# Causal attention of a small decoder: scores in halves of a step, on four row groups of TensorE

**Trace summary.** One profiled execution on the slowest core, in us unless ns is written; L12 is line 12 of the kernel. 1 busy time (PEld: TensorE's weight loads), 2 busy tenths in 40 slices (PEclk: granted clock), 3 DMA queues, 4 the chain that ended last, 5 costly groups with the idle time before them and its releaser, 6 DMA issues.

```text
span 516.1 us, 7421 instructions
## 1 busy us (share of the span) xinstructions
PE 420.5 (81%) x2834; PEld 250.5 (49%) x2834; DVE 263.3 (51%) x675; ACT 213.0 (41%) x405; POOL 96.8 (19%) x152
## 2 busy tenths in 40 slices
PE   0898684878895986789777699999999966795996
PEld 0546443554462554466574344354534553444636
DVE  3789968343635346125333586335423375763261
ACT  1695333456663654456233240334433523331120
POOL 3200537261361224001011360000000020010000
PEclk9999978989997999799989796579756997988899
DMA  8100000030000000000030000000000000000000
GB/s 311 42 0 1 2 0 1 1 122 1 1 1 0 2 1 2 0 3 1 1 138 0 1 1 1 0 1 1 1 0 1 2 1 1 0 1 11 10 0 22
DMA packets 4786, 8.90 MB, mean 17 GB/s; under 512 B 400, under 2 KB 3600, under 8 KB 4368
## 3 DMA queue, kind: packets, MB, share of 16 engines
q1 hardware_dynamic: 4752, 8.43, 4.8%
HBM read 7.90 MB, written 0.52 MB: 16 GB/s over the span
## 4 chain that ended last, share of the span: by engine, by line
PE 44%; DVE 8%; ACT 3%; issue 2%; POOL 1%; DVEq 0%; ACTq 0%
PE ps L850 4%; PE ps L829 3%; PE ps L710 3%; PE ps L831 2%; PE ps L735 2%; PE ps L752 2%; PE ps L670 2%; PE ps L708 2%; PE ps L584 2%; PE ps L733 1%; PE ps L687 1%; PE ps L703 1%; PE ps L759 1%; ACT regB L980 1%; PE ps L741 1%
## 5 line engine op out<-in xcount | busy, mean ns | idle before, releaser
L980 ACT ACTIVATE regA<-ps,shift,rnk 128x256 f32<-128x256 f32 x80 | 37.8, 572 | 27.6 <-PE ps L584 20.9
L1033 ACT ACTIVATE regA<-ps 128x512 f32<-128x512 f32 x48 | 27.8, 597 | 37.2 <-PE ps L735 34.2
L1488 POOL TENSOR_TENSOR rnk<-ssq,half 128x8 f32<-128x8 f32 x24 | 40.3, 1679 | 2.0
L1350 DVE TENSOR_REDUCE regA<-ps 128x2 f32<-128x512 f32 (+1 forms) x48 | 31.2, 687 | 17.0 <-PE ps L703 15.0
L1473 POOL TENSOR_SCALAR rtmp<-mv 128x2 f32<-128x2 f32 x24 | 5.5, 228 | 178.6 <-DVE mv L1101 178.1
L881 ACT ACTIVATE regA<-ps 128x256 f32<-128x256 f32 (+2 forms) x44 | 20.9, 502 | 31.3 <-PE ps L723 17.2
L457 PE MATMUL ps<-w_k,regB 128*128 128x128 f32 x96 | 17.2, 323 | 18.1 <-DVE regB L1170 17.4
L1069 ACT ACTIVATE regA<-ps 128x512 f32<-128x512 f32 x18 | 10.8, 597 | 48.8 <-PE ps L829 48.8
L584 PE MATMUL ps<-regA,regB 64*128 64x256 f32 x128 | 18.8, 411 | 14.2 <-ACT regA L881 3.4
L1163 DVE TENSOR_TENSOR regA<-ps,regA 128x256 f32<-128x256 f32 x16 | 6.8, 425 | 38.4 <-PE ps L467 38.1
L980 ACT ACTIVATE regB<-ps,shift,rnk 128x256 f32<-128x256 f32 x48 | 22.8, 578 | 8.7 <-PE ps L584 8.7
(11 more groups left out here) (289 smaller groups left out, 989.9 us busy)
## 6 DMA issues: line engine op xcount, KB each, us to landing
regB<-in_e SPq DMA_DIRECT2D x1, 1736.0 KB, 6.8
w_x<-in_xw SPq DMA_DIRECT2D x1, 1219.0 KB, 11.0
w_k<-in_k SPq DMA_DIRECT2D x1, 1157.0 KB, 6.5
regA<-in_h SPq DMA_DIRECT2D x1, 544.0 KB, 6.3
w_m<-in_m SPq DMA_DIRECT2D x1, 530.0 KB, 7.3
w_f<-in_f SPq DMA_DIRECT2D x1, 514.5 KB, 9.1
x<-in_x SPq DMA_DIRECT2D x1, 512.0 KB, 4.2
cx<-in_ctx SPq DMA_DIRECT2D x1, 512.0 KB, 8.5
```

Of the source, the lines that this page charges most:

```text
L980: last = act.activation(pT[n % XH][:, kt, :], scores[:, kt, :], ACT.Exp, bias=shift[:, 1:2], scale=rnk[:, kt // 2, 2 * b + kt % 2, n % XH: ...
L1033: act.activation(pT1[:, n % 3, part * 512:(part + 1) * 512], pbank(for_act, key), ACT.Exp, scale=1.0 / 11.3125)\
L1350: vec.tensor_reduce(dst, pbank(for_vec, key).rearrange("p (j k) -> p j k", j=heads), AX.X, ALU.max).then_inc(vec_free, 1)
L1488: pool.tensor_tensor(rnk[:, s, tile, :], ssq[:, s, tile, :], half[:, 0:XH], ALU.pow).then_inc(rnk_ready, 1)
```

**Old kernel.**

| | before |
|---|---|
| median of three runs | 521.52 us |
| profiled execution: time, span | 517.89 us, 516.1 us |
| TensorE matmuls busy | 420.5 us (81%) |
| TensorE weight loads busy | 250.5 us (49%) |
| VectorE busy | 263.3 us (51%) |
| ScalarE busy | 213.0 us (41%) |
| GpSimd busy | 96.8 us (19%) |
| granted TensorE clock, mean | 0.89 |

**Task.**

```python
x = x + _L1_attn_ref(_layernorm(x, axis=-1), L1_attn_qw, L1_attn_kw, L1_attn_vw, L1_attn_ow)
...
        Q = (x @ qw).reshape(batch, seq, n_heads, n_dim)     # 16 heads of 8
...
        score = Q @ jnp.swapaxes(K, -1, -2) / jnp.sqrt(jnp.float16(dim))
        score = score.astype(jnp.float32)
        mask = jnp.tril(jnp.ones((1, 1, seq, seq), dtype=jnp.float32))
        score = score - 10000000000.0 * (1.0 - mask)
        weights = jax.nn.softmax(score, axis=-1)
        attn = weights @ V.astype(jnp.float32)
        merged = jnp.transpose(attn, (0, 2, 1, 3)).reshape(batch, seq, dim)
        out = merged @ ow.astype(jnp.float32)
```

**Patch.** A step now takes the four heads of one block j, one in each row group g. A step has two halves (gp = 0 and 1). Each half fills two banks with row scores of step n and two with transposed scores of step n - 4, from complementary row groups: four mask matmuls of 256 columns, four score matmuls of up to 256, four of 128. One head's 384 columns lie in one bank, and VectorE and ScalarE read two neighbouring banks with one instruction when the pair does not wrap around the four. In a step `pv` and `back` come first, now two and three steps behind the columns.

```diff
--- before.py
+++ after.py
@@ -107,6 +107,14 @@
             b = uses.first + uses.number[key] % 4
             return ps[:, b * 512:b * 512 + n]
+
+        def two_banks(uses, first, second):
+
+            assert uses.number[second] == uses.number[first] + 1
+            b = uses.first + uses.number[first] % 4
+            if uses.number[first] % 4 < 3:
+                return [(ps[:, b * 512:(b + 2) * 512].rearrange("p (g n) -> p g n", g=2), slice(0, 2))]
+            return [(pbank(uses, key).unsqueeze(1), slice(k, k + 1)) for k, key in enumerate((first, second))]
         w_m, w_x, w_f = sb("w_m", [P, width(SPEC_M)]), sb("w_x", [P, width(SPEC_X)]), sb("w_f", [P, width(SPEC_F)])
@@ -224
...
-        mx = a.f32(B * 2 * 16).rearrange("p (b q i j) -> p b q i j", b=B, q=2, i=4)
+        mx = a.f32(B * 2 * 16).rearrange("p (b q j g) -> p b q j g", b=B, q=2, j=4)
...
-        pT1 = a.f32(3 * 1536).rearrange("p (v n) -> p v n", v=3)
+        pT1 = a.f32(3 * 1536).rearrange("p (v g n) -> p v g n", v=3, g=4)
@@ -349,23 +357,21 @@
             if step == "head":
                 UNIT[s, tile] = len(UNIT)
-        AORDER = [("row", 0, i) for i in range(4)] + [("stack", 0, 0)]
-        for n in range(4 * B + 4):
+        AORDER = [("scores", n, gp) for n in range(4) for gp in range(2)]
+        for n in range(4 * B + 5):
             b, i = n // 4, n % 4
-            if b + 1 < B:
-                AORDER.append(("row", b + 1, i))
+            if 0 <= n - 2 < 4 * B:
+                AORDER.append(("pv", (n - 2) // 4, (n - 2) % 4))
+            if 0 <= n - 3 < 4 * B:
+                AORDER.append(("back", (n - 3) // 4, (n - 3) % 4))
+            if n >= 8 and i == 0:
+                AORDER.append(("out", b - 2, 0))
+            if b < B and i == 0:
+                AORDER.append(("stack", b, 0))
             if b < B:
-                AORDER.append(("col", b, i))
-            if 0 <= n - 1 < 4 * B:
-                AORDER.append(("pv", (n - 1) // 4, (n - 1) % 4))
-            if 0 <= n - 2 < 4 * B:
-                AORDER.append(("back", (n - 2) // 4, (n - 2) % 4))
-            if b + 1 < B and i == 3:
-                AORDER.append(("stack", b + 1, 0))
-            if n >= 4 and i == 2:
+                AORDER += [("scores", n + 4, 0), ("scores", n + 4, 1)]
+            if n >= 4 and i == 3:
                 AORDER.append(("turn", b - 1, 0))
-            if n >= 4 and i == 3:
-                AORDER.append(("out", b - 1, 0))
             AORDER += [(step, 0, 0) for step in {
                 12: ["rows5", "turn5", "queries"], 13: ["spectra"], 14: ["delays", "weights"], 15: ["mix", "out5"], 16: ["rows6", "turn6"],
@@ -376,6 +382,14 @@
         EORDER += [("turn6", 1, 0), ("up", 0, 6), ("logits", 1, 0), ("up", 0, 7), ("down", 0, 0), ("choice", 1, 0), ("down", 0, 1)]
         EORDER += [("up", 1, c) for c in (8, *range(8))] + [("down", 1, 2), ("down", 1, 3)]
         LORDER = AORDER + EORDER
+
+        def rows_of(n, gp):
+
+            return [(n // 4, n % 4, g) for g in (2 * gp, 2 * gp + 1)] if n < 4 * B else []
+
+        def columns_of(n, gp):
+
+            return [(n // 4 - 1, n % 4, g) for g in (2 - 2 * gp, 3 - 2 * gp)] if n >= 4 else []
         da_ready, conv_ready, w_ready, gated, ysq_ready = sem("da_ready"), sem("conv_ready"), sem("w_ready"), sem("gated"), sem("ysq_ready")
@@ -689,27 +703,36 @@
             for kind, b, i in LORDER:
                 p, c, pair = b, i, (2 * b, 2 * b + 1)
-                n, r, at = 4 * b + i, 32 * i, b * S
-                if kind == "row":
-
-
-                    if n % 4 == 0:
-                        act_has(("st", b // 2, 0, 3))
-                        vec_has(("st", b // 2, 1, 3))
-                    mask = KB["mask_row"].unsqueeze(1)
-                    t = vec_bank(("row", b, i, 0)).rearrange("p (j k) -> p j k", j=4)
-                    pe.matmul(t, KB["ident"], mask.broadcast_to([P, 4, P]), start=True, stop=False, skip_group_check=True)
-                    for j in range(4):
-                        last = pe.matmul(t[:, j, :], qst[r:r + 32, 0, j, at:at + P], kst[r:r + 32, j, at:at + P],
-                                         start=False, stop=True, skip_group_check=True)
-                    last.then_inc(vec_full, 1)
-                    for jj in range(2):
-                        t = vec_bank(("row", b, i, 1 + jj)).rearrange("p (j k) -> p j k", j=2)
-                        pe.matmul(t[:, :, P:S], KB["ident"], mask.broadcast_to([P, 2, P]), start=True, stop=False, skip_group_check=True)
-                        for j in range(2):
-                            last = pe.matmul(t[:, j, :], qst[r:r + 32, 0, 2 * jj + j, at + P:at + S], kst[r:r + 32, 2 * jj + j, at:at + S],
-                                             start=False, stop=True, skip_group_check=True)
-                        last.then_inc(vec_full, 1)
+                n, at = 4 * b + i, b * S
+                if kind == "scores":
+
+
+                    first, second = rows_of(b, i), columns_of(b, i)
+                    if first and b % 8 == 0 and i == 0:
+                        act_has(("st", b // 8, 0, 3))
+                        vec_has(("st", b // 8, 1, 3))
+                    if second and b % 4 == 0 and i == 0:
+                        act_has(("st2", second[0][0], 1))
+                    rows = [vec_bank(("row", *key)) for key in first]
+                    cols = [act_bank(("col", *key)) for key in second]
+                    for banks, at, name in ((rows, P, "mask_row"), (cols, 0, "mask_col")):
+                        for t in banks:
+                            pe.matmul(t[:, at:at + 2 * P].rearrange("p (m k) -> p m k", m=2), KB["ident"],
+                                      KB[name].unsqueeze(1).broadcast_to([P, 2, P]), start=True, stop=False, skip_group_check=True)
+                    for t, (bb, j, g) in zip(rows, first):
+                        r, at = slice(32 * g, 32 * g + 32), bb * S
+                        pe.matmul(t[:, 0:S], qst[r, 0, j, at + P:at + S], kst[r, j, at:at + S], start=False, stop=True, skip_group_check=True)
+                    for t, (bb, j, g) in zip(cols, second):
+                        r, at = slice(32 * g, 32 * g + 32), bb * S
+                        pe.matmul(t[:, P:3 * P], kst[r, j, at:at + P], qst[r, 1, j, at:at + S], start=False, stop=True, skip_group_check=True)
+                    for t, (bb, j, g) in zip(rows, first):
+                        r, at = slice(32 * g, 32 * g + 32), bb * S
+                        pe.matmul(t[:, S:S + P], qst[r, 0, j, at:at + P], kst[r, j, at:at + P], start=False, stop=True,
+                                  skip_group_check=True).then_inc(vec_full, 1)
+                    for t, (bb, j, g) in zip(cols, second):
+                        r, at = slice(32 * g, 32 * g + 32), bb * S
+                        pe.matmul(t[:, 0:P], kst[r, j, at + P:at + S], qst[r, 1, j, at + P:at + S], start=False, stop=True,
+                                  skip_group_check=True).then_inc(act_full, 1)
                 elif kind == "stack":
                     pe.wait_ge(mneg_ready, b + 1)
@@ -723,34 +746,16 @@
                                 last = pe.matmul(o[:, qt * P:(qt + 1) * P], mneg[:, b % 2, qt, j, :], KH["ident"], start=False, stop=True,
                                                  skip_group_check=True)
                         last.then_inc(act_full, 1)
-                elif kind == "col":
-
-                    if i == 0:
-                        act_has(("st2", b, 1))
-                    mask = KB["mask_col"].unsqueeze(1)
-                    for jj in range(2):
-                        t = act_bank(("col", b, i, jj)).rearrange("p (j q) -> p j q", j=2)
-                        pe.matmul(t[:, :, 0:P], KB["ident"], mask.broadcast_to([P, 2, P]), start=True, stop=False, skip_group_check=True)
-                        for j in range(2):
-                            last = pe.matmul(t[:, j, :], kst[r:r + 32, 2 * jj + j, at:at + P], qst[r:r + 32, 1, 2 * jj + j, at:at + S],
-                                             start=False, stop=True, skip_group_check=True)
-                        last.then_inc(act_full, 1)
-                    t = act_bank(("col", b, i, 2)).rearrange("p (j q) -> p j q", j=4)
-                    pe.matmul(t, KB["ident"], mask.broadcast_to([P, 4, P]), start=True, stop=False, skip_group_check=True)
-                    for j in range(4):
-                        last = pe.matmul(t[:, j, :], kst[r:r + 32, j, at + P:at + S], qst[r:r + 32, 1, j, at + P:at + S],
-                                         start=False, stop=True, skip_group_check=True)
-                    last.then_inc(act_full, 1)
                 elif kind == "pv":
-                    act_has(("col", b, i, 2))
+                    act_has(("col", b, i, 1))
                     if n == 0:
                         pe.wait_ge(va1_ones, 1)
                     t = act_bank(("apv", b, i))
-                    for j in range(4):
```

(43 more changed lines are left out.)

**Outcome.** The edit saved 5.6% of the run time.

The changed kernel takes 492.56 us (median of four runs, 491.22 to 493.05) against 521.33 us (median of four, 519.96 to 523.24): ratio 0.944, 95% interval 0.941 to 0.948, so 28.8 us less. On the chip of the first four experiments 13 runs of the kernel before took 507.0 us (mean granted clock 0.912) to 521.4 us (0.882), median 519.99; ratios given there are against its three shortest runs alone (507.0 to 512.3 us), the only ones of its faster state, and medians stand beside them.

The account below looks back on a forecast made before the run. TensorE was taken as the limit, busy throughout from 318 to 396 us. Twelve full steps give 18 us, four late steps 2 us, drain costs 1 us: 19 us off 521.5, so 502.5 us, range 493 to 512.

Parts of the forecast that it names:

- The work of the scores: Score matmuls of a step: four changes instead of twelve, and overlapping row groups, save 1.3 to 1.7 us at full clock.
- The readers: VectorE some 3.1 us a step; with TensorE's 3.0 us and scores needing both readers' banks free, 3.7 us a step.
- twelve full steps (66 us now, 5.5 each) I take 1.5 us each, 18 us: Main term of the sum: the full steps of the stage, taken as 66 us, become 18 us shorter.
- more at the lower clock: Full steps: the saving of 1.3 to 1.7 us at full clock is larger at the lower clock; no size given.
- The late steps and the drain: End of the stage: four late steps give 2 us, one more step of drain costs 1 us.
- The way to the other side: Row groups do not overlap, TensorE stopping for readers gets the lower clock: about 527 us; slower by over 1%, 0.03.

Follow-up runs that it names:

- the first four experiments: Changed kernel with one row group a step, 512.33 us; that with masks one by one, 547.03; changed kernel with every mask twice, 495.74; with the earlier order, 489.86.

**Why the prediction was half right.**

The direction held, and so did the account of TensorE's shorter work; the larger cause, the clock, had no term in the sum. 19 us were forecast, 28.8 us came, and the time of 492.6 us lies just below the range of 493 to 512 us.

**The main cause of the 28.8 us is TensorE's clock; the second is shorter work.** In the twelve steps from the first to the thirteenth values matmul the time fell from 76.2 us at a mean granted clock of 0.74 to 48.1 us at 1.00. When the kernel before was given nothing but a second copy of each mask matmul, more work, the same twelve steps ran at 1.00 and took 68.8 us, and the whole kernel 507.6 us against 520.7 us. Taking the added 10.2 us off, an estimate, about 17.6 us of the 28.1 us gained are the clock and 10.5 us the shorter work.

**The work of the scores: right.** The prediction split the 3.42 us of scores in a step into 2.13 us of columns and 1.3 us for twelve changes between 128-row masks and 32-row scores, 0.11 us each. With the masks put back one by one, twelve more changes a step made a step at the upper clock 1.22 us longer (3.71 to 4.93 us), 0.10 us each. It forecast that neighbouring score matmuls on different row groups overlap. They do, fully: four of 256 columns take 0.12 us together. With all heads of a step in one row group the scores of a half step took 0.76 us instead of 0.27, a full step 3.71 us instead of 2.73 to 3.11, and the kernel 512.3 us. Of TensorE's work it forecast 1.3 to 1.7 us less in a step at full clock; a step went from 4.50 us without a pause to 3.11 us with 2.8 of them busy, 1.7 us less work. The Trainium skill, page "TensorEngine Tiling (Array Packing)", section "Theoretical Speedup", gives up to 4x for a dimension of 32 or less; the trace agrees, with 0.12 us for four where one costs 0.11.

**The readers: wrong in a plain step, to the safe side.** The prediction had VectorE at 3.1 us a step and set the step to 3.7 us at the upper clock, for waits on both readers. VectorE was busy for 29.9 us in the twelve steps, 2.5 us each. A plain step, one without the stack of the queries, is 3.11 us with one wait, 0.33 us on a bank that ScalarE frees late, or 2.73 us without it. The wait comes from the paired reads: with each bank read by itself it was gone, a step took 2.73 us and the kernel 486.1 us. Not foreseen were the waits once a batch, around the stacking of the negated maxima into the queries (up to 0.50 us ahead of it and 0.69 to 0.84 us behind it). With them a step at the upper clock went only from 6.33 to 5.74 us, and so the shorter work is worth 0.9 us a step in the mean of the twelve and not the 1.4 to 1.8 us of a plain step.

**The step that failed: "twelve full steps (66 us now, 5.5 each) I take 1.5 us each, 18 us".** Both numbers were mis-sized. Twelve steps took 76.2 us, 6.35 us each; 66 us hold between ten and eleven of them (63.2 us from the first to the eleventh values matmul). And the saving was 28.1 us, 2.3 us a step. That the two numbers leave 48 us for these steps, and 48.1 us is what they took, is luck: the length before was too small by as much as the saving. The forecast said "more at the lower clock", but it had no term for the clock itself to rise, from 0.74 in the mean over these steps to 1.00. The lower level was seen in the rows (0.54 for 29 us) and treated as given. The rise was worth about 17.6 us, by the estimate above, and was the largest part of the gain.

**The late steps and the drain: cancelling misses.** The forecast gave 2 us gained in the last four steps and 1 us lost in the drain. In the traces the last three steps became 4.2 us longer (15.5 to 19.7 us, at a clock of 0.83 instead of 1.00, and now with work of the next part among them), 3.0 us were gained after them and 2.8 us before the first values matmul, and 4.9 us were lost ahead of the stage. Together that is 3.3 us lost where 1 us was to be gained.

**The way to the other side: its link did not appear.** It put the time at 527 us by joining two things: no overlap, and pauses in TensorE's work that bring the lower clock. Overlap was there, and the clock rose while pauses appeared (busy 98% before, 88% after). With the masks doubled in the changed kernel TensorE was busy for 94% of the twelve steps, and the clock stayed at 1.00 as well.

**The order does nothing for the time.** With the order of before put back in the changed kernel (in a step the scores first, then values one step behind and transposes two), it took 489.9 us.

**What to carry to other kernels.**

When a stretch runs at the lower clock level, ask what TensorE is doing in it before counting its matmuls at that level for good: a change in what fills its time can lift the level, and here that was worth more (about 17.6 us, an estimate) than the work removed (10.5 us). Put matmuls of one tile shape together (a change cost 0.10 us here) and lay neighbouring 32-row matmuls on different row groups and different banks (0.27 us instead of 0.76 for eight). When the engine that makes the data is the limit, as here, read each bank by itself rather than two at once, so that it comes free early (2.73 us a step instead of 3.11); and count steps by one marker instruction, never by the length of a stretch.

**What the runs showed of the hardware.**

The lower level (1.2 GHz, shown as 0.50) came while TensorE never paused. In the kernel before:

```profile
370.00:390.00 20.00, 20.00 (x107) 7.42 (x99) 7.57 (x16) 5.12 (x10) 0.00 (x0) 0.50 0.00 1
```

Here TensorE was busy for 20.00 of 20.00 us with masks and serial 32-row scores, at half speed. Adding 128-row columns, by making every mask twice, lifted the level to 1.00 up to the last values matmul, both in the kernel before (twelve steps at 0.74, then 1.00) and in the changed one (first part 0.64 to 1.00, last 0.83 to 1.00). The Trainium skill, page "TensorE: Matmul & The Clock Gate", section "What's actually happening", says that the default is the throttled state and that activity releases it. By the profile's busy share this trace does not agree: it was 100% at the lower level here and 88% at the upper one.

The level is not fixed by the work alone: the kernel with one row group a step ran the same kind of steps at 0.51 (310 to 345 us) and at 1.00 (352 to 400 us) in one execution, and the kernel before ran once in 507.0 us at a mean clock of 0.912 where it mostly took 520 us at 0.885. The changed kernel's 492.6 us is 14 us below even that run, on another chip. What starts and ends such a stretch stays open. So does how much of the lift in the changed kernel comes from each of its parts, for overlap and fewer changes both alter what fills TensorE's time; the kernel with neither (547.0 us, with 16 changes a step where the kernel before has twelve) had 0.63 over its twelve steps, the one with fewer changes alone 0.86, and the one with both 1.00. The rows for the middle one:

```profile
331.80:393.90 62.10, 59.27 (x560) 39.12 (x559) 31.05 (x94) 30.63 (x56) 1.88 (x4) 0.86 0.01 1
```
